# Two-layer attention and expert network: the first layer's expert work is ordered so that its last three positions hold rows of late token tiles only, and its routing arithmetic is spread out

## The edit

The last three positions of the first layer's experts (`LAST0 = 3`, 256 rows each) are filled only with rows whose token tile is 12 or above; the 128-row positions come from index 1 on instead of index 4. The slots of the rows are computed with a second bound and a second shift for each expert for this. The results of the last three positions signal a semaphore of their own. The middle loads its groups 0 to 2 when the first 20 positions have landed, and waits for the last three ahead of group 3. Of the 8 multiplications of the middle, VectorE does groups 0, 1, 2, 5 (before: 0, 4) and GpSimd the others.

The routing chain is cut finer and has more instructions. The steps behind `route_best` leave the head of the kernel for the quad loop: a slot is one `row_max` of the loop, counted from quad 0. The steps up to `route_rank` stand in every second slot and those behind it in every third, so that the last stands at slot 86, in quad 21. The scatter begins at quad 26 (before: 12) and ends where it did.

```diff
+BEGUN = 12
+LAST0 = -(-((NT - BEGUN) * P - E * (SLOTS - 1)) // SLOTS)
+MIXED0 = B * S // SLOTS - LAST0
-BY_DVE = (0, 4)
+BY_DVE = (0, 1, 2, 5)
-ROUTED = 1
+ROUTE_RANK, ROUTE_EVERY = 10, 3
-SCATTER0 = 12
+SCATTER0 = 26
-ORDER0 = in_order(FULLS[0], 4, 3)
+LAST0_AT = MIXED0 * SLOTS + HALVES * P
+ORDER0 = in_order(MIXED0, 1, 3) + [(MIXED0 + HALVES + j, LAST0_AT + SLOTS * j, 2) for j in range(LAST0)]
...
         for g in range(NG):
             r = g % loaded
             wait_if(sp, s["x_ok"], g - loaded + 1)
+            if g == BEGUN // GT:
+                sp.wait_ge(R.arrived[XRING], 16 * 2 * LAST0)
             sp.dma_start(y[r][:], D["tok0"][0:B * S, :].rearrange("(p t) d -> p t d", p=P)[:, GT * g:GT * (g + 1), :]
                          ).then_inc(y_in[r], 16)
...
             for r in range(XRING):
-                sp.wait_ge(R.arrived[r], landed_all(ORDER0, XRING, r))
+                sp.wait_ge(R.arrived[r], landed_all(ORDER0[:MIXED0 + HALVES], XRING, r))
             sync_m(sp)
...
-                    if n == 0 and x == 1:
+                    if n == 2 and x == 3:
                         rank(pe)
...
         def route_totals(dve):
-            step(dve, dve.tensor_copy(total[:, 0:1], upto[:, 0, NT - 1:NT]))
-            step(dve, dve.tensor_tensor(total[:, 1:E], upto[:, 1:E, NT - 1], upto[:, 0:E - 1, NT - 1], ALU.subtract))
+            step(dve, dve.tensor_copy(held[:, 0:1], upto[:, 0, NT - 1:NT]))
+            step(dve, dve.tensor_tensor(held[:, 1:E], upto[:, 1:E, NT - 1], upto[:, 0:E - 1, NT - 1], ALU.subtract))
+
+        def route_over(dve):
+            step(dve, dve.scalar_tensor_tensor(out=held[:, half], in0=upto[:, :, NT - 1], scalar=0.5 - P,
+                                               in1=upto[:, :, BEGUN - 1], op0=ALU.add, op1=ALU.subtract))
+            step(dve, dve.tensor_tensor(over[:], held[:].unsqueeze(2).to_broadcast(starts),
+                                        R.tile_start[:].unsqueeze(1).to_broadcast(starts), ALU.is_gt))
 
         def route_tiles(dve):
-            step(dve, dve.tensor_tensor(over[:], total[:].unsqueeze(2).to_broadcast([P, E, B * S // SLOTS]),
-                                        R.tile_start[:].unsqueeze(1).to_broadcast([P, E, B * S // SLOTS]), ALU.is_gt))
             step(dve, dve.tensor_reduce(tiles[:], over[:], X, ALU.add))
-            step(dve, dve.tensor_scalar(rows[:, 0:E], tiles[:], float(SLOTS), None, ALU.mult))
+            step(dve, dve.tensor_scalar(rows[:, full], tiles[:, full], float(SLOTS), None, ALU.mult))
+
+        def route_kept(dve):
+            step(dve, dve.tensor_tensor_scan(kept[:, 1:E + 1], tiles[:, half], R.zeros[:, 0:E], 0.0, ALU.add, ALU.add))
+            step(dve, dve.tensor_scalar(kept[:, 1:E + 1], kept[:, 1:E + 1], float(LAST0), float(SLOTS), ALU.min, ALU.mult))
 
         def route_halves(dve):
-            step(dve, dve.tensor_tensor(tiles[:], total[:], rows[:, 0:E], ALU.is_gt))
-            step(dve, dve.tensor_scalar(rows[:, E:2 * E], tiles[:], float(P), None, ALU.mult))
+            step(dve, dve.tensor_tensor(kept_rows[:], kept[:, 1:E + 1], kept[:, 0:E], ALU.subtract))
+            step(dve, dve.tensor_tensor(tiles[:, full], held[:, full], rows[:, full], ALU.is_gt))
+            step(dve, dve.tensor_scalar(rows[:, half], tiles[:, full], float(P), None, ALU.mult))
 
         def route_ends(dve):
+            step(dve, dve.tensor_tensor(rows[:, full], rows[:, full], kept_rows[:], ALU.subtract))
             step(dve, dve.tensor_tensor_scan(ends[:], rows[:], R.zeros[:, 0:2 * E], 0.0, ALU.add, ALU.add))
             step(dve, dve.tensor_tensor(gap[:, 0:2], R.caps[0][:],
                                         ends[:].rearrange("p (n e) -> p n e", n=2)[:, :, E - 1], ALU.subtract))
+
+        def route_gap(dve):
             step(dve, dve.tensor_reduce(gap[:, 2:3], gap[:, 0:2], X, ALU.min))
-            step(dve, dve.scalar_tensor_tensor(out=ends[:, E:2 * E], in0=gap[:, 2:3].to_broadcast([P, E]), scalar=0.0,
-                                               in1=ends[:, E:2 * E], op0=ALU.max, op1=ALU.add))
+            step(dve, dve.scalar_tensor_tensor(out=ends[:, half], in0=gap[:, 2:3].to_broadcast([P, E]), scalar=0.0,
+                                               in1=ends[:, half], op0=ALU.max, op1=ALU.add))
+            step(dve, dve.tensor_tensor(start[:], ends[:], rows[:], ALU.subtract))
+
+        def route_bounds(dve):
+            step(dve, dve.tensor_tensor(shift_by[:, full], start[:, half], ends[:, full], ALU.subtract))
+            step(dve, dve.tensor_tensor(bound[:, half], held[:, full], kept_rows[:], ALU.subtract))
+            step(dve, dve.tensor_tensor(bound[:, full], rows[:, full], bound[:, half], ALU.min))
+
+        def route_last(dve):
+            step(dve, dve.scalar_tensor_tensor(out=shift_by[:, half], in0=kept[:, 0:E], scalar=float(LAST0_AT),
+                                               in1=bound[:, half], op0=ALU.add, op1=ALU.subtract))
+            step(dve, dve.tensor_tensor(behind[:], rows[:, full], start[:, half], ALU.subtract))
+            step(dve, dve.tensor_tensor(shift_by[:, half], shift_by[:, half], behind[:], ALU.add))
 
         def route_starts(dve):
-            step(dve, dve.tensor_tensor(start[:], ends[:], rows[:], ALU.subtract))
-            step(dve, dve.tensor_tensor(shift_by[:], start[:, E:2 * E], ends[:, 0:E], ALU.subtract))
             step(dve, dve.tensor_tensor(start[:, 1:E], start[:, 1:E], upto[:, 0:E - 1, NT - 1], ALU.subtract))
-            step(dve, dve.tensor_tensor(rows[:, 1:E], rows[:, 1:E], upto[:, 0:E - 1, NT - 1], ALU.add))
-
-        def route_beyond(dve):
-            step(dve, dve.tensor_tensor(count[:], slot[:], rows[:, 0:E].unsqueeze(2).to_broadcast([P, E, NT]), ALU.is_ge))
-
-        def route_shift(dve):
-            step(dve, dve.tensor_tensor(count[:], count[:], shift_by[:].unsqueeze(2).to_broadcast([P, E, NT]), ALU.mult))
+            of = bound[:].rearrange("p (n e) -> p n e", n=2)[:, :, 1:E]
+            step(dve, dve.tensor_tensor(of, of, upto[:, 0:E - 1, NT - 1].unsqueeze(1).to_broadcast(bases), ALU.add))
+
+        beyond = [count[:], hit[:].rearrange("p t e -> p (t e)").rearrange("p (e t) -> p e t", e=E)]
+
+        def route_beyond(dve, n):
+            step(dve, dve.tensor_tensor(beyond[n], slot[:], bound[:, E * n:E * (n + 1)].unsqueeze(2).to_broadcast([P, E, NT]),
+                                        ALU.is_ge))
+
+        def route_shift(dve, n):
+            step(dve, dve.tensor_tensor(beyond[n], beyond[n],
+                                        shift_by[:, E * n:E * (n + 1)].unsqueeze(2).to_broadcast([P, E, NT]), ALU.mult))
 
         def route_slots(dve):
             step(dve, dve.tensor_tensor(slot[:], slot[:], start[:, 0:E].unsqueeze(2).to_broadcast([P, E, NT]), ALU.add))
 
-        def route_slots_beyond(dve):
-            step(dve, dve.tensor_tensor(slot[:], slot[:], count[:], ALU.add))
+        def route_slots_beyond(dve, n):
+            step(dve, dve.tensor_tensor(slot[:], slot[:], beyond[n], ALU.add))
...
+            step(dve, dve.tensor_tensor(before, R.tile_row[0][:, 0:front].unsqueeze(2).to_broadcast([P, front, 2 * E]),
+                                        ends[:].unsqueeze(1).to_broadcast([P, front, 2 * E]), ALU.is_ge))
+            step(dve, dve.tensor_reduce(owner[0][:, 0:front], before, X, ALU.add))
+
+        def route_owner_last(dve):
+            step(dve, dve.tensor_scalar(last_ends[:], kept[:, 1:E + 1], float(LAST0_AT), None, ALU.add))
+            step(dve, dve.tensor_tensor(before_last, R.tile_row[0][:, front:ROUTED0].unsqueeze(2).to_broadcast([P, LAST0, E]),
+                                        last_ends[:].unsqueeze(1).to_broadcast([P, LAST0, E]), ALU.is_ge))
+            step(dve, dve.tensor_reduce(owner[0][:, front:ROUTED0], before_last, X, ALU.add))
...
-        def route_step(dve, n):
+        def route_step(dve, h):
+            if h < 2 * ROUTE_RANK:
+                n = h // 2 if h % 2 == 0 else -1
+            else:
+                n = ROUTE_RANK + (h - 2 * ROUTE_RANK) // ROUTE_EVERY if (h - 2 * ROUTE_RANK) % ROUTE_EVERY == 0 else -1
             if n == 0:
-                route_count(dve)
+                route_is_best(dve)
+            elif n == 1:
+                route_hits(dve)
+            elif n == 2:
+                route_first(dve)
+            elif n == 3:
+                route_pick(dve)
+            elif n == 4:
+                route_mask(dve)
+            elif n == 7:
+                route_count(dve)
...
             route_best(dve)
-            route_hits(dve)
-            route_pick(dve)
-            route_mask(dve)
...
-                    route_step(dve, QUAD * (n - ROUTED) + x)
+                    route_step(dve, QUAD * n + x)
...
-                                        e_y_out[r][:, k, :], None).then_inc(R.arrived[r], 16)
+                                        e_y_out[r][:, k, :], None
```

(92 more changed lines are left out.)

## The computation

```python
# x: (16, 256, 128) f32, 4096 tokens
xn = _layernorm(x)
s = _L0_attn_ref(xn, ...)          # causal, 16 heads of 8, relative bias, projection, residual, layer norm
g = _silu(_L0_ffn_ref(xn, ...))    # 8 experts, top 1:
#   top1 = argmax(xn @ gate_W + gate_b)
#   h = gelu(xn @ W1[e] + b1[e]);  out = h @ W2[e] + b2[e]   for e = top1      (DFF = 512)
x = x + s * g
xn = _layernorm(x)
s = _L1_attn_ref(xn, ...)          # one head of 128, xpos rotation, decay
g = _silu(_L1_ffn_ref(xn, ...))    # 8 experts, top 2, and one shared expert    (H = 256)
x = x + s * g
```

## The kernel as it stood

| | |
|---|---|
| median of 3 runs | 638.77 us (635.6 to 640.62) |
| profiled execution: its own time | 638.5 us |
| profiled execution: span | 636.7 us |
| TensorE busy in the span | 581.5 us (91%) |
| VectorE busy | 451.2 us (71%) |
| GpSimd busy | 420.1 us (66%) |
| ScalarE busy | 380.4 us (60%) |
| mean granted clock, 1 is full | 0.963 |

### Its profile

How to read it: one execution, slowest core, us unless ns; L and a number is a source line. 1 busy time by engine, 2 the same in 40 slices (tenths; PEclk the granted TensorE clock), 3 DMA queues, 4 the chain that set the end, 5 groups by cost and what they waited for, 6 DMA issues and landing times.

```text
span 636.7 us, 15136 instructions
## 1 busy us (share of the span) xinstructions
PE 581.5 (91%) x4724; PEld 475.8 (75%) x4724; DVE 451.2 (71%) x1896; ACT 380.4 (60%) x925; POOL 420.1 (66%) x481
## 2 busy tenths in 40 slices
PE   7987899999999999999988918999799799999996
PEld 4765677777777777769887805888689799999982
DVE  6489977777777777745798739488999544444477
ACT  6644787888888878775343428444688543333332
POOL 8464577787887778863767559003777777777750
PEclk8967999999999999999999967899999899999999
DMA  7634645545545445734777731000114658898476
GB/s 250 185 103 133 201 130 172 162 149 165 165 152 149 150 152 165 222 102 129 234 240 232 245 117 39 0 2 20 51 57 137 226 166 248 249 276 266 159 234 205
DMA packets 67998, 102.44 MB, mean 161 GB/s; under 512 B 9328, under 2 KB 45808, under 8 KB 67920
## 3 DMA queue, kind: packets, MB, share of 16 engines
q1 hardware_dynamic: 58016, 76.68, 41.2%
q0 software_dynamic: 7168, 16.40, 7.1%
q10 hardware_dynamic: 2736, 8.41, 3.3%
HBM read 68.27 MB, written 33.18 MB: 159 GB/s over the span
## 4 chain that ended last, share of the span: by engine, by line
PE 56%; DVE 17%; POOL 10%; DMA 6%; issue 6%; ACT 4%; SPq 1%; DVEq 0%; POOLq 0%; ACTq 0%
PE a_p_s L1749 7%; POOL slots L1665 7%; PE a_p_s L790 4%; PE a_p_o L818 4%; PE a_p_t L803 4%; PE a_p_t L805 3%; PE a_p_t L804 3%; DMA a_stacks<-parts 3%; PE a_p_misc L1761 3%; PE a_p_t L1749 2%; PE a_p_s L881 2%; PE a_p_qk L1761 2%; PE a_p_t L896 2%; PE a_p_o L822 2%; PE a_p_s L791 2%
## 5 line engine op out<-in xcount | busy, mean ns | idle before, releaser
L1665 POOL DMA_INDIRECT slots<-k_xn,k_pos x64 | 67.2, 1050 | 58.3 <-DVE k_pos L474 39.2
L1140 DVE CUSTOM_DVE_ANT_0 a_high<-a_p_s,f_shared 128x256 f32<-128x256 f32 x168 | 70.6, 420 | 31.8 <-PE a_p_s L791 31.4
L1436 POOL TENSOR_TENSOR a_high<-a_high,a_top 128x768 f32<-128x768 f32 x42 | 61.8, 1471 | 34.6 <-DVE a_top L1140 34.2
L1048 ACT ACTIVATE a_prob_more<-a_p_t 128x384 f32<-128x384 f32 x128 | 63.1, 495 | 30.2 <-PE a_p_t L805 28.3
L790 PE MATMUL a_p_s<-a_stacks 72*128 72x256 bf16 x256 | 72.3, 284 | 8.3 <-DVE a_top L1140 6.1
L1984 DVE TENSOR_TENSOR a_e_ws<-a_p_s,a_e_ws 128x512 f32<-128x512 f32 (+1 forms) x39 | 25.1, 643 | 53.2 <-ACT a_e_ws L1894 53.2
L1479 POOL DMA_INDIRECT tok<-a_fill,a_e_ids x39 | 39.0, 1001 | 31.6 <-DVE a_fill L1367 20.6
L791 PE MATMUL a_p_s<-a_stacks 72*128 72x128 bf16 x256 | 57.0, 223 | 0.0
L1749 PE MATMUL a_p_s<-a_fill,a_stacks 128*128 128x256 f32 (+1 forms) x236 | 53.3, 362 | 0.0
L1436 POOL TENSOR_TENSOR f_cos_sin<-f_cos_sin,a_top 128x768 f32<-128x768 f32 x22 | 32.3, 1469 | 28.9 <-DVE a_top L1140 28.7
L1672 POOL DMA_INDIRECT tok<-a_e_ws,a_e_ids x43 | 41.8, 973 | 13.1 <-issue 12.8
(11 more groups left out here) (365 smaller groups left out, 1835.2 us busy)
## 6 DMA issues: line engine op xcount, KB each, us to landing
a_stacks<-parts SPq DMA_DIRECT2D x64, 288.0 KB
a_stacks<-in_W SPq DMA_DIRECT2D x39, 384.0 KB, 4.4
a_e_ws<-in_W SPq DMA_DIRECT2D x23, 514.0 KB, 3.5
slots<-a_fill ACTq DMA_DIRECT2D x19, 432.0 KB, 2.4
parts<-a_part SPq DMA_DIRECT2D x32, 192.0 KB, 2.4
a_stacks<-slots SPq DMA_DIRECT2D x29, 144.0 KB, 4.1
a_fill<-slots SPq DMA_DIRECT2D x19, 144.0 KB, 3.1
k_x<-in_x SPq DMA_DIRECT2D x8, 256.0 KB, 4.7
```

The costliest lines, as they stand in the source:

```text
L1048: act.activation(prob[m % 2][x], p_t[n % 2][:, 0:S + P], ACT.Exp, scale=-1.0).then_inc(s["prob_ok"], 1)
L1140: dve.tensor_tensor_reduce(out=out[:, x, :], in0=p_s[n % banks][:, cols], in1=bias_q[:, h, at], scale=-1.0, scalar=3.0e38, op0=ALU.add, op ...
L1436: pool.tensor_tensor(arg[:, 0:subtracted, :], arg[:, 0:subtracted, :], top[r][:, t, 0:subtracted].unsqueeze(2).to_broadcast([P, subtracted ...
L1665: pool.indirect_dma_start(D["slots1"], bass.IndirectOffsetOnAxis(ap=R.pos[n][:, t:t + 1], axis=0), R.xn[:, t, :], None).then_inc(done, 16)
```

## A guess before measuring

VectorE was taken to bound the first quads and the middle's groups. From 638.8 us, 2 at the head, 5 in the first quads and 6 between the layers came off, giving 626 us, 80% between 618 and 635.

## Timing with the edit

The kernel now needs 0.59% less time.

| | before | changed |
|---|---|---|
| median of 20 runs | 639.69 us (634.74 to 644.82) | 635.11 us (633.19 to 642.2) |
| ratio, 95% interval | | 0.9941 (0.9921 to 0.9961) |
| profiled execution: its own time | 638.5 us | 637.48 us |
| profiled execution: span | 636.7 us | 635.7 us |
| VectorE busy in the span | 451.2 us | 463.7 us |

What follows compares the result with a forecast made beforehand.

Steps and rivals of the forecast that it cites:

- 2 us at the head: Kernel head: five routing-chain steps leave it, so the quads start about 2 us earlier.
- 5 us in the first quads: First quads: thinning the 17 steps crowding quads 1 to 5 takes back 5 us of TensorE's idle and clock loss.
- 6 us between the layers: Middle between the layers: group 3 is added near 379.5 us instead of 385.4, 6 us less; later groups keep their pace.
- the added instructions go where VectorE is 79% busy, and mostly fit: Quads that take the spread routing steps: VectorE's free time mostly absorbs the added instructions; no cost in the sum.
- strongest way to end slower: Quads 5 to 21: some 15 added waiting steps put VectorE behind TensorE, ending near 646 us; slower by over 1%: 0.04.

## Review

### Why the prediction was wrong

- Forecast were 626 us, from 2 us at the head, 5 us in the first quads and 6 us between the layers. Measured were 635.1 us, 0.6% faster.
- The main cause of the small gain is that the spread routing steps collide with GpSimd's subtractions. A routing instruction of VectorE on 8 numbers per partition takes 0.17 us alone and up to 1.48 us while GpSimd subtracts, and ends when the subtraction does; VectorE's time for the routing rose from 17.0 to 32.0 us. With the later 23 steps one per quad behind the second of its four row minima, where GpSimd is mostly still, the same instructions took 20.2 us and the kernel 624.09 us (ratio 0.9711). With these steps moved on by one row minimum, to where the subtraction has just been released, they took 36.4 us and the kernel 637.17 us (ratio 0.9943). That is 13 us for the place alone, with instructions, quads and scatter unchanged.
- The step that failed is "the added instructions go where VectorE is 79% busy, and mostly fit". It priced them at nothing. From batch 1 to batch 5 the changed kernel lost 13.7 us, and it ended the attention 5.0 us later than before.
- The term between the layers was right. The forecast had the middle's group 3 added about 6 us earlier relative to the expert part, since only its data have to wait for the last three positions. It was added 10.8 us behind TensorE's last expert work, 17.6 us before the change, and the later groups kept their pace (the last 21.9 us behind it, against 28.7 us). With the early loads and the new split of the multiplications undone the kernel took 643.39 us, 8 us more than the change. How this divides between the two is open.
- The 2 us at the head were right: from the gate logits to the first row minimum it takes 1.2 us, 3.1 us before. The 5 us in the first quads were too low: from the first row minimum to the end of the first batch of attention it takes 23.0 us, 31.7 us before. It is the quads behind them that gave this back.
- With the collisions mostly taken away the three gains stand together: 624.09 us, 2 us below the forecast. That it comes so near is in part luck, since the gains and costs in the quads were not split as it had them.
- The forecast had this as its strongest way to end slower, at 646 us, but by the number of waiting steps. Their number costs little where they are well placed: with the longer routing behind the second row minimum, the attention ended 6.2 us earlier than before the change.
- It was to be read in the trace of before. The chain held a scaling of 128x8 numbers at 51.12 us that took 1.48 us, and VectorE's timeline has the same operation at 0.17 us, one row minimum earlier:

```profile
50.16 0.17 DVE L1261 TENSOR_SCALAR a_rows<-a_tiles 128x8 f32<-128x8 f32 x1
...
51.12 1.47 DVE L1265 TENSOR_SCALAR a_rows<-a_tiles 128x8 f32<-128x8 f32 x1
```

GpSimd's timeline of that kernel has a subtraction that ends at 52.56 us, where the second scaling ends at 52.59:

```profile
51.09 1.47 POOL L1436 TENSOR_TENSOR a_high<-a_high,a_top 128x768 f32<-128x768 f32 x1 [2.34 <-DVE a_top L1140]
```

The forecast took the 1.48 us as the step's own length.

- With the longer routing put back into the old places, the kernel took 641.36 us, so the spreading as made does help, by 4 to 6 us; well placed it is worth 17 us (641.36 against 624.09).

### What to carry to other kernels

When one instruction of a kind takes several times what its neighbours of the same shape take, look at what GpSimd does at that moment: if the ends agree, as they do within 0.04 us in the lines shown, it waited for GpSimd, and its price depends on its place. Small VectorE steps that are woven into a loop belong into the part of the loop's period in which GpSimd is still; here the period is four row minima. A spacing of three puts the steps through every phase of it, the bad ones too, and so does a spacing of one; a spacing of four keeps them in one phase. The slack of an engine has to be set against the length that the added instructions will have there, not against their length alone.

### What the runs showed of the hardware that was not expected

- Moving small VectorE instructions by about 1 us changed their summed time from 20.2 to 36.4 us, and the kernel by 13 us. Blocked were not only instructions with two tensor inputs in SBUF but also the one-input scaling (`TENSOR_SCALAR` of 128x8 in the run with the later steps one minimum on: 1.45 us at 76.60 us, against 0.17 us for the same instruction where GpSimd is still). In the Trainium skill, page "SBUF — State Buffer", section "Who interferes with whom", `tensor_scalar` is among those that can take the shared pair; these lengths agree.
- Reductions were not held up: with the later steps behind the second minimum, one of 128x256 at 43.12 us took 0.41 us in the midst of a subtraction of 1.47 us, and each reduction of the longer routing has the same length in every trace, to 0.01 us.
- The granted clock of TensorE over the first quads (32 to 100 us) was 0.87 before, 0.92 with the change, and 1.00 and 0.97 with the later steps behind the second and the third row minimum. It does not follow TensorE's idle time of the whole stretch, which was 8.7, 6.9, 3.6 and 9.4 us of the 68. It fell behind single gaps: before the change TensorE did nothing from 32 to 34 us, and the clock was 0.50, the lower of its two levels, from 34 to 44 us; it worked 0.9 us between 52 and 56 us, and the clock was 0.50 from 56 to 60. And it differs between traces of the same attention code: at 38 to 40 us it was 0.50 in the changed kernel and 1.00 with only the middle put back.
